# Expert rows added into the output in DRAM by indirect stores, in place of a gather and sum at the end

**Profiler page.** One profiled execution on the slowest core, in us unless ns is written; L12 is line 12 of the kernel. 1 busy time (PEld: TensorE's weight loads), 2 busy tenths in 40 slices (PEclk: granted clock), 3 DMA queues, 4 the chain that ended last, 5 costly groups with the idle time before them and its releaser, 6 DMA issues. The chain is left out here.

```text
span 1787.1 us, 27570 instructions
## 1 busy us (share of the span) xinstructions
PE 1556.5 (87%) x8434; PEld 1318.9 (74%) x8434; DVE 1158.3 (65%) x2414; ACT 767.4 (43%) x1629; POOL 519.0 (29%) x485
## 2 busy tenths in 40 slices
PE   4577666999996999999999999999999996599970
PEld 3465554787785888888888888888888885488860
DVE  7678846744434877778777787777776785233324
ACT  3444425344432645455455455454555551133320
POOL 2687641201100422233222332223211323100006
PEclk8788887999997999999999999999999997699995
DMA  4331233799702132222322223222000104655718
GB/s 141 118 141 59 106 107 135 228 287 287 151 1 68 56 112 92 80 88 70 110 86 86 86 76 106 89 92 71 28 26 25 54 26 189 240 221 188 257 71 264
DMA packets 157117, 210.65 MB, mean 118 GB/s; under 512 B 9696, under 2 KB 102240, under 8 KB 154736
## 3 DMA queue, kind: packets, MB, share of 16 engines
q1 hardware_dynamic: 150768, 167.73, 29.1%
q0 software_dynamic: 6272, 41.95, 6.6%
HBM read 104.39 MB, written 105.25 MB: 117 GB/s over the span
## 5 line engine op out<-in xcount | busy, mean ns | idle before, releaser
L1365 ACT ACTIVATE prob<-p_s,a_bias,q_rs 128x512 f32<-128x512 f32 x256 | 199.0, 777 | 39.4 <-DVE a_bias L1438 38.9
L1373 ACT ACTIVATE pt_hi<-p_t 128x512 fp32r<-128x512 f32 x256 | 152.8, 597 | 72.4 <-PE p_t L1587 72.4
L1431 DVE TENSOR_REDUCE neg_max<-p_s 128x1 f32<-128x512 f32 x256 | 174.0, 680 | 3.1 <-PE p_s L111 2.7
L1452 DVE TENSOR_TENSOR pt_lo<-p_t,pt_hi 128x512 fp32r<-128x512 f32 x256 | 174.5, 682 | 0.3 <-ACT pt_hi L1373 0.3
L1269 POOL TENSOR_TENSOR q_rs<-q_ms,power 128x4 f32<-128x4 f32 x64 | 75.3, 1176 | 307.3 <-DVE q_ms L1426 307.3
L109 PE MATMUL p_o<-pt_hi,v_in 128*128 128x256 f32 x512 | 154.0, 301 | 1.1 <-issue 0.9
L1587 PE MATMUL p_t<-ident,prob 128*128 128x128 f32 x1024 | 153.8, 273 | 0.6 <-DVE prob L1447 0.5
L111 PE MATMUL p_o<-pt_hi,v_in 128*128 128x256 f32 x512 | 143.1, 279 | 0.0
L110 PE MATMUL p_o<-pt_lo,v_in 128*128 128x256 f32 x512 | 142.4, 278 | 0.0
L1587 PEld LDWEIGHTS p_t<-ident,prob 128*128 128x128 f32 x1024 | 122.7, 141 | 18.8 <-DVE prob L1447 1.8
L1421 DVE SCALAR_TENSOR_TENSOR q_lo<-p_q,qw,q_hi 128x512 fp32r<-128x512 f32 x64 | 48.0, 751 | 135.6 <-ACT q_sq L1359 135.6
(11 more groups left out here) (284 smaller groups left out, 4271.1 us busy)
## 6 DMA issues: line engine op xcount, KB each, us to landing
expert_rows<-f_zeros SPq DMA_DIRECT2D x16, 2304.0 KB, 19.4
e_w<-expert_weights POOLq DMA_DIRECT2D x8, 3072.0 KB, 12.1
expert_weights<-m_hi SPq DMA_DIRECT2D x48, 256.0 KB, 2.1
expert_weights<-m_raw SPq DMA_DIRECT2D x48, 256.0 KB, 2.3
normed_rows<-expert_rows SPq DMA_DIRECT2D x39, 256.0 KB, 5.4
expert_results<-e_y SPq DMA_DIRECT2D x39, 256.0 KB, 2.3
keys_split<-k_out SPq DMA_DIRECT2D x4, 2048.0 KB, 6.4
values_split<-v_out SPq DMA_DIRECT2D x4, 2048.0 KB, 11.3
```

Source lines behind the costliest of these rows:

```text
L1365: act.activation(prob[:, u % 4, :], score_bank(it, u)[:, :], ACT.Exp, bias=bias[:, u:u + 1], scale=q_rs[:, u // TT % 2, u % TT:u % TT + 1] ...
L1373: act.activation(pt_hi[:, u // 2 % 2, :, (u % 2) * P:(u % 2 + 1) * P], p_t[u % 2][:, :].rearrange("p (t n) -> p t n", t=TT), ACT.Copy).the ...
L1431: dve.tensor_reduce(neg_max[:, u:u + 1], score_bank(it, u)[:, :], AX.X, ALU.max, negate=True).then_inc(max_made.sem, 1)
L1452: dve.tensor_tensor(pt_lo[:, u // 2 % 2, :, (u % 2) * P:(u % 2 + 1) * P], p_t[u % 2][:, :].rearrange("p (t n) -> p t n", t=TT), f32(pt_hi[ ...
```

**Old kernel.**

| what | us |
|---|---|
| time, median of 3 | 1784.97 (1782.06 to 1785.19) |
| the profiled execution's own time | 1788.91 |
| its span in the trace | 1787.1 |
| busy: TensorE, VectorE, ScalarE, GpSimd | 1556.5, 1158.3, 767.4, 519.0 |

**Reference program.**

```python
probs = softmax(xf @ gate_weight.T + xf @ gate_delta.T)
routing_weights, selected = top_k(probs, 2)
routing_weights = routing_weights / routing_weights.sum(-1, keepdims=True)
gup = xf @ gate_up_proj[e]                       # with its LoRA part
gates, h = split(gup, 2)
out = (silu(gates) * h) @ down_proj[e]           # with its LoRA part
y = sum over the two selected experts of out * routing_weight
x = x + tanh(g_ffn[1]) * y
```

**Change tried.** The rows that are scattered are 516 values wide: 512 of the normalised token, its two shares, its number plus one, and its best expert. All four batches of x are first copied to `out` in DRAM. For every tile VectorE works out, from these four values, the share and the number of the token in each of the 128 rows (`mark`); rows of a tile that hold no token (share 0) get numbers of tokens of which none is in the tile (`vector_hot`, `tensor_spares`, `vector_pads`). ScalarE's copy out of PSUM applies the share, and GpSimd stores the tile by an indirect DMA that adds to `out`. Each such store waits for the one before. Row loads are issued by ScalarE, four tiles ahead, expert weights by SyncE. The result tensor, the gathers, the additions on VectorE and the last stores are gone. Buffers `xt_hi` and the row space are laid out by batch, so that a row has room for the four values; the zero fill goes in pieces of 129 values in place of 128.

```diff
-            dve.tensor_tensor(self.share[:, :, b * TT:(b + 1) * TT], self.top[:, :, 0:2].rearrange("p t k -> p k t"),
-                              inv.unsqueeze(1).to_broadcast([P, 2, TT]), ALU.mult).then_inc(steps.sem, 1)
+            dve.tensor_tensor(self.tail_of(b, 0, 2), self.top[:, :, 0:2],
+                              inv.unsqueeze(2).to_broadcast([P, TT, 2]), ALU.mult)
+            dve.tensor_copy(self.tail_of(b, 2, 3), self.token[:, b * TT:(b + 1) * TT].unsqueeze(2))
+            dve.tensor_copy(self.tail_of(b, 3, 4), self.place[:, :, 0:1]).then_inc(steps.sem, 1)
...
+    def sync_keep(self, sp, b, out):
+        sp.dma_start(out[b * S:(b + 1) * S, :].rearrange("(t p) d -> p t d", p=P),
+                     self.K.x[:, b * TT:(b + 1) * TT, :]).then_inc(self.kept.sem, 16)
...
-                                in_=self.xn(b, t), in_offset=None).then_inc(self.scattered[k].sem, 16)
+                                in_=self.row_of(b, t), in_offset=None).then_inc(self.scattered[k].sem, 16)
...
+        for t in range(2):
+            for e in range(E):
+                ins = dve.tensor_scalar(self.hot[:, t * E + e, :], self.column[:, :], self.hot_at[:, t, e:e + 1], None,
+                                        ALU.is_equal)
+        ins.then_inc(self.hot_made.sem, 1)
+    def tensor_spares(self, pe, bank):
+        pe.wait_ge(self.hot_made.sem, self.hot_made.at(0))
+        for e in range(E):
+            for t in range(2):
+                ins = pe.matmul(bank[:, e:e + 1], self.hot[:, t * E + e, :], self.router.token[:, t:t + 1],
+                                start=t == 0, stop=t == 1)
+        ins.then_inc(self.spares_found.sem, 1)
...
+    def vector_pads(self, dve, counts, bank):
+        r, step, sem = self.router, self.step, self.steps.sem
+        slot = r.token[:, 0:1]
+        dve.wait_ge(self.spares_found.sem, self.spares_found.at(0))
+        dve.tensor_scalar(self.few[:, :], counts, float(P), None, ALU.is_lt).then_inc(sem, 1)
         dve.wait_ge(sem, step.next())
-        dve.tensor_tensor(self.result[:, :, :], self.result[:, :, :], r.row[:, :, :], ALU.add).then_inc(sem, 1)
+        dve.scalar_tensor_tensor(self.few[:, :], bank[:, 0:E], slot, self.few[:, :], ALU.subtract,
+                                 ALU.mult).then_inc(sem, 1)
         dve.wait_ge(sem, step.next())
-        dve.tensor_copy(self.results[:, :, :], self.result[:, :, :]).then_inc(self.results_made.sem, 1)
-
-
-def stage_experts(K, rows, results, split, out):
+        dve.tensor_scalar(self.spared[:, 0:1], self.few[:, 0:1], slot, None, ALU.add)
+        dve.tensor_tensor(self.spared[:, 1:E], self.few[:, 1:E], self.few[:, 0:E - 1], ALU.subtract)
+        dve.tensor_scalar(self.spared[:, E:E + 1], self.few[:, E - 1:E], -1.0, None, ALU.mult).then_inc(sem, 1)
+        dve.wait_ge(sem, step.next())
+        dve.tensor_tensor(self.skipped[:, :, :], self.past[:, :, :],
+                          self.spared[:, 1:E + 1].unsqueeze(1).to_broadcast([P, NT, E]), ALU.mult).then_inc(sem, 1)
+        dve.wait_ge(sem, step.next())
+        dve.tensor_reduce(self.pad[:, :], self.skipped[:, :, :], AX.X, ALU.add).then_inc(sem, 1)
+        dve.wait_ge(sem, step.next())
+        dve.tensor_scalar(self.pad[:, :], self.pad[:, :], self.spared[:, 0:1], None, ALU.add).then_inc(sem, 1)
...
-            sp.wait_ge(plan.made.sem, plan.made.at(0))
-            for n in range(2):
-                sp.wait_ge(route.scattered[n].sem, route.scattered[n].at(B * TT - 1))
-
-            def load_x(i):
-                at = sp.value_load(plan.row_i[0:1, i:i + 1], min_val=0, max_val=ROWS - P)
-                if i >= XB:
-                    sp.wait_ge(x_turned.sem, x_turned.at(i - XB))
-                sp.dma_start(x_in(i % XB), rows[bass.ds(at, P), :]).then_inc(x_loaded[i % XB].sem, 16)
-
-            def store_y(i):
-                sp.wait_ge(y_out.sem, y_out.at(i))
-                sp.dma_start(results[i * P:(i + 1) * P, :], y[:, i % 3, :]).then_inc(y_stored[i % 3].sem, 16)
-
-            for i in range(XB):
-                load_x(i)
-            for i in range(NT):
-                if i + XB < NT:
-                    load_x(i + XB)
-                store_y(i)
-
-            for j in range(T):
-                sp.wait_ge(added.sem, added.at(2 * j + 1))
-                sp.dma_start(out[j * P:(j + 1) * P, :], K.x[:, j, :]).then_inc(stored.sem, 16)
-            sp.wait_ge(stored.sem, stored.at(T - 1))
+            def load_weights(e):
+                if e:
+                    sp.wait_ge(w_loaded.sem, w_loaded.at(e - 1))
+                sp.dma_start(f32(w[:, e % SLOTS, :, :, :]), split[e]).then_inc(w_loaded.sem, 16)
+            route.sync_keep(sp, end, out)
+            load_weights(0)
+            load_weights(1)
+            sp.wait_ge(x_loaded[2].sem, x_loaded[2].at(0))
+            load_weights(2)
+            for e in range(SLOTS, E):
+                last = sp.value_load(plan.release_i[0:1, e - SLOTS:e - SLOTS + 1], min_val=1, max_val=NT + 1)
+                sp.wait_ge(y_made.sem, last)
+                sp.sem_inc(K.apart, 1)
+                load_weights(e)
+            sp.wait_ge(route.kept.sem, route.kept.at(B - 1))
         @block.gpsimd
         def _(pool):
-            def load_weights(e):
-                if e:
-                    pool.wait_ge(w_loaded.sem, w_loaded.at(e - 1))
-                pool.dma_start(f32(w[:, e % SLOTS, :, :, :]), split[e]).then_inc(w_loaded.sem, 16)
-
-            load_weights(0)
             route.pool_rstd(pool, end, 0, 2)
             route.pool_rstd(pool, end, 2, 2)
             plan.pool_constants(pool)
-            for n in range(2 * TT):
-                route.pool_scatter(pool, end - 1, n, rows)
-            load_weights(1)
-            for n in range(2 * TT):
-                route.pool_scatter(pool, end, n, rows)
-            load_weights(2)
-            pool.wait_ge(plan.made.sem, plan.made.at(0))
-            for e in range(SLOTS, E):
-                last = pool.value_load(plan.release_i[0:1, e - SLOTS:e - SLOTS + 1], min_val=1, max_val=NT + 1)
-                pool.wait_ge(y_made.sem, last)
-                pool.sem_inc(K.apart, 1)
-                load_weights(e)
-            pool.wait_ge(plan.results_made.sem, plan.results_made.at(0))
-            for i in range(NT - 3, NT):
-                wait_stored(pool, i)
-            for m in range(2 * T):
-                j, k = divmod(m, 2)
-                if m >= GB:
-                    pool.wait_ge(added.sem, added.at(m - GB))
+            for b in (end - 1, end):
+                for n in range(2 * TT):
+                    route.pool_scatter(pool, b, n, rows)
+            pool.wait_ge(route.kept.sem, route.kept.at(B - 1))
+            def add_rows(i):
+                pool.wait_ge(index_made.sem, index_made.at(i))
+                pool.wait_ge(y_out.sem, y_out.at(i))
+                if i:
+                    wait_stored(pool, i - 1)
                 pool.indirect_dma_start(
-                    out=got(m % GB), out_offset=None, in_=results,
-                    in_offset=bass.IndirectOffsetOnAxis(ap=plan.results[:, k, j:j + 1], axis=0)
-                ).then_inc(back[m % GB].sem, 16)
+                    out=out, out_offset=bass.IndirectOffsetOnAxis(ap=index[:, i:i + 1], axis=0),
+                    in_=y[:, i % YB, :], in_offset=None, compute_op=ALU.add).then_inc(y_stored[i % YB].sem, 16)
+            for i in range(NT):
+                add_rows(i)
+            wait_stored(pool, NT - 1)
...
+            def load_x(i):
+                at = act.value_load(plan.row_i[0:1, i:i + 1], min_val=0, max_val=ROWS - P)
+                if i >= XB:
+                    act.wait_ge(x_turned.sem, x_turned.at(i - XB))
+                    act.wait_ge(index_made.sem, index_made.at(i - XB))
+                act.dma_start(x_in(i % XB), rows[bass.ds(at, P), :]).then_inc(x_loaded[i % XB].sem, 16)
...
             def y_copy(i):
                 act.wait_ge(y_made.sem, y_made.at(i))
-                if i >= 3:
-                    wait_stored(act, i - 3)
-                act.activation(y[:, i % 3, :], p_y[i % 2][:, :], ACT.Copy).then_inc(y_out.sem, 1)
-
+                act.wait_ge(index_made.sem, index_made.at(i))
+                if i >= YB:
+                    wait_stored(act, i - YB)
+                act.activation(y[:, i % YB, :], p_y[i % 2][:, :], ACT.Copy,
+                               scale=share[:, i:i + 1]).then_inc(y_out.sem, 1)
+            act.wait_ge(plan.made.sem, plan.made.at(0))
+            for n in range(2):
+                act.wait_ge(route.scattered[n].sem, route.scattered[n].at(B * TT - 1))
+            for i in range(AHEAD):
+                load_x(i)
             x_split(0)
             for i in range(NT):
                 if i + 1 < NT:
...
+                if i + AHEAD < NT:
+                    load_x(i + AHEAD)
             y_copy(NT - 1)
...
+            def mark(i):
+                mine = slice(i, i + 1)
```

(156 more changed lines are left out.)

2 lines of the change are left out of this document (1 added, 1 removed).

**Forecast.** TensorE was taken to set the pace at 4.8 us per tile. 1785 us less 48.5 for the tail, less 2 (3 gained at the start, 1 lost to added work), gave 1735 us, range 1729 to 1765.

**After the run.** Slower: a run takes 1.9% more time than it did.

The changed kernel takes 1819.24 us (median of 4, 1814.58 to 1820.17) against 1784.92 us before (median of 4): 1.9% longer, ratio 1.0191 with a 95% interval of 1.0171 to 1.0211. The forecast was 1735 us. The profiled execution took 1814.58 us, its span is 1812.8 us, 25.7 us more than before.

What follows compares the result with a forecast made beforehand.

Steps and rivals of the forecast that it cites:

- the cycle of a store: In the chain of adding stores: issue, landing and wake-up take 4 to 4.5 us, under TensorE's 4.8 us per tile.
- Four buffers would take up what weight loads delay: In the chain of stores: four result buffers absorb the delays that weight loads cause; no separate size given.
- The tail that falls away: Behind the last tile: gathers, additions and last store vanish, 53 us less one 4.5 us indirect store, 48 to 49 gained.
- The start of the stage: At the expert stage's start: fewer loads go out first, about 3 us gained, against 1 us of added work.
- Small steps on VectorE and ScalarE fit into slack: Per tile: five small VectorE steps, a row load's issue on ScalarE and kept copies of x cost no time.
- The other side: In the store chain: an addition taking 6.5 us per tile, 66 us over 39 tiles, gives 1801 us; slower: chance 0.10.

**Why the prediction was wrong.**

**The main cause.** The prediction was 1735 us. The change made the kernel slower (1784.9 to 1819.2 us) because its adding stores form one chain, and the chain is slower than TensorE. Each store, which adds a tile's rows into the output, waits for the landing of the one before. From first to last the 39 stores started (1803.1 - 1552.8) / 38 = 6.59 us apart, where TensorE had taken 4.79 us per tile. With only that chain split in two, by adding odd tiles into a second tensor (so its output lacks them), the kernel took 1767.2 us; with the second tensor and row loads seven tiles ahead, 1748.9 us.

**The step that failed: the cycle of a store.** The prediction put issue, landing and wake-up of an adding store at 4 to 4.5 us, from a plain scatter's 2.7 to 3.1 us and a guess for the addition, and concluded that the chain stays under TensorE's 4.8 us. The trace after shows 5.1 us from issue to landing at the median and 0.7 to 0.8 us more until the next store begins; with no late weight loads beside them the stores started 5.85 us apart. Two terms were short. The first is the addition: plain stores in the same place took 3.1 us at the median, so it adds 2 us, 0.6 of them at issue; with the addition left out and the chain kept, the kernel took 1758.0 us. The second is the time between a landing and the next start. The prediction took 4.5 us for a store's landing alone in the tail, and then 4 to 4.5 us for landing and wake-up together in the chain. Yet the trace before had the wake-up: its last result store started at 1733.93 and had landed 2.04 us later, at 1735.97, and the first gather that waited for it started here, 0.82 us behind:

```profile
1736.79 1.02 POOL normed_rows L2166
```

With its own 4.5 us the sum would have been 5.3 us, over the 4.8 us that it had to stay under.

**Four buffers would take up what weight loads delay: wrong.** The prediction counted on four result buffers for the stores that weight loads delay. Buffers help only a chain that can catch up. Beside the five late weight loads one store each took 9.4 to 11.5 us, and each such delay stayed. With the weight loads of experts 3 to 7 left out, stores started 5.85 us apart in place of 6.59, 28 us over the loop, and the time fell from 1819.2 to 1786.4 us. The rest, (5.85 - 4.79) x 38 = 40 us, is the chain's own. The two add up to the 68 us by which the stores ran longer than TensorE's pace. With the chain split in two and those weight loads left out, the kernel took 1745.4 us, 10 us from the forecast.

**The tail that falls away: right in kind, wrong in size.** The gathers, the additions on VectorE and the last stores are gone. Of the 53.2 us behind the last copy 26.8 stay: three stores that stand in line, the last one, and 4.9 us after its landing in which the trace records nothing. The prediction counted one store of 4.5 us. The stores in line come from the slow chain; the 4.9 us at the end stay in every variant, also where the chain keeps up, and make half of the 10 us above.

**The start of the stage: no gain seen.** The prediction counted 2 us gained, mostly from a shorter first row load. That load was indeed shorter, 2.96 us in place of 8.63. But the last scatter landed after 5.55 us in place of 2.72, and the stage itself began some 4.5 us later, at 1501.1 in place of 1496.6, its first statistics before and after:

```profile
1496.62 0.71 DVE a_w_raw L1783
...
1501.14 0.71 DVE a_w_raw L1809
```

TensorE's first transpose of a tile stood at about 1540 us in either kernel. The other scatters were slower too: the last eight landed after 8.5 falling to 5.5 us, before after 5.9 falling to 2.7. The second expert's weights were in flight until 1528.5 beside them, before until 1523.5; the last scatter was issued at 1528.9. That their backlog is the reason is likely, not shown; the copy of x had landed at 1506.6. Of the 4.5 us, 3 us lie ahead of the second attention: with the zero fill in pieces of 516 bytes TensorE waited 6.3 us for its first weights, with pieces of 512 bytes 3.1 us, as before. The rest, 1.6 us within the second attention, isn't explained. With the old pieces the kernel took 1814.3 us, against 1819.2 us, a gain that the scatter of the times doesn't establish: kernels that differ only behind that point, all with pieces of 516 bytes, issued the last copy of x to the output anywhere between 1500.3 and 1505.6 us. The wait named above varied from 4.4 to 8.2 us among them, and was longest where the copy went out last.

**Small steps on VectorE and ScalarE fit into slack: right.** With two chains and no late weight loads, stores started every 4.73 us with all this work in place.

**The other side was named, and it came.** The prediction's strongest way to a slower kernel was an addition that takes 6.5 us per tile in the chain, 1801 us, with a chance of 0.10. The stores started 6.59 us apart; that the two figures agree is in part luck, since only 5.85 us are the chain's own and the rest are stretched stores. The time was 18 us above 1801. In the spans of the profiled executions the gap is 10 us (1812.8 against 1787.1 - 48.5 - 2 + 66 = 1802.6), mainly 4.9 us at the end, the 2 us that the start didn't give, and 2 us because the chain lost 68 us in place of 66. The other 8 or so are scatter: the profiled execution was 4.7 us faster than the median after and 3.9 us slower than the median before. The mechanism was seen; its size and so its chance were wrong.

**A second cost behind the first.** Row loads now go out four tiles ahead, before they went eight ahead. Beside a weight load one takes over 12 us, and with two chains TensorE waited 15.5 us for them; issued seven ahead, they cost 1.6 us, and the time fell from 1767.2 to 1748.9 us. In the changed kernel itself TensorE waited 10.4 us for them, but the slow chain hides it: apart from the five stretched ones no store started more than 7.6 us after the one before, and those behind which a late row load is the last wait (12.3 us in three waits) started 5.5 to 5.8 us after it, as the others.

The Trainium skill, "DMA: Bandwidth & Descriptors", section "Rules for kernel authors", says that an accumulating DMA reads its destination and writes it later with nothing holding the bytes in between, so one must wait for the earlier DMA's semaphore. That is why the chain can't simply be dropped while a token's two experts add to the same row; no run here shows what happens without the wait. A token's two rows lie with two different experts, though, so full tiles of one expert share no row of the output; whether it would do to wait only between experts, without a second tensor, was not tried. The same page, section "Anatomy of one DMA — SWDGE (gpsimd) path", gives about 2.0 us plus bytes over 436 GB/s, which by its figures is an estimate of 2.6 us for 262 kB; the plain store's 2.7 us at the least agrees with it (3.1 us at the median), the adding store's 4.3 us at the least and 5.1 us at the median do not.

**What to carry to other kernels.**

Where transfers must follow one another, compare the whole cycle (issue, landing, and the time until the next begins) with the pace of the engine that feeds them, and measure it with the very kind of transfer that will be used: a chain that is slower than its feeder doesn't recover from a long transfer and fills its buffers (here four), while the chain of plain stores, with 0.9 us to spare per tile, recovered from one of 11.0 us. Work moved out of a tail into a loop is free only if its rate fits the loop. If it doesn't, a second independent chain is what to look for (here a second destination; its final sum was not built or timed), and loads whose landing stretches beside large transfers have to go out further ahead.

**What the runs showed of the hardware.**

- An indirect store of 128 rows of 2 KB with addition held GpSimd for 1.55 us and landed 5.1 us after its start at the median (4.3 at the least); without addition 0.95, and 3.1 us (2.7). From a landing to the next store's start 0.7 to 0.8 us passed.
- In the changed kernel, beside 3 MB weight loads, an adding store took up to 11.5 us and a row load of 258 KB up to 12.6 us, against medians of 5.1 and 2.8 us; without those loads the longest adding store took 7.2 us.
- Zero fills of 2.3 MB in pieces of 516 bytes landed after 34.5 us, in pieces of 512 bytes after 19.3 us. The Trainium skill, "DMA: Bandwidth & Descriptors", section "How a descriptor splits into AXI transactions", says of reads that a transfer piece which doesn't start at a multiple of 256 bytes begins with a partly used transaction. The fill's pieces of 516 bytes, laid end to end, mostly start so where they are written. The direction agrees, but the section's sentence on the start speaks of reads alone, and start and length were not varied apart.
- With two chains, after 8 us in which TensorE was busy for 4.22 us because a row load was late (granted clock 0.92), its granted clock was 0.61 over the next 7 us, a mean between the two levels of 1.2 and 2.4 GHz (0.50 and 1.00), and 1.00 after that. Such waits cost more than their length: taking 13.9 us of them away (15.5 to 1.6) brought 18 us.
- In every run that ended with a store of GpSimd, 4.9 to 5.1 us passed between its landing and the end of the span; before, with a store of SyncE at the end, it was 0.4 us. The cause isn't shown.
